# Router bias folded into the logits matmul, later steps for marking and placing, and a shorter unrolled start on ScalarE

## Chip, cores and metric

One core of one Trainium2 chip. The metric is the device time of one execution in microseconds. Three runs of the kernel before gave 1767.22, 1768.94 and 1778.18 us; the median is 1768.94 us.

## What is computed

A graph layer over 6250 nodes of 256 features and 200,000 edges. The part that the change touches is the router of the mixture of experts, which comes after aggregation over the edges:

```
xn = _layernorm(x)
x  = x + gnn(xn, src, dst, ...) + mix(xn, ...)
y  = _layernorm(x)
rh = relu(y @ router_w1 + router_b1)              # 256 -> 128
expert_logits = softmax(rh @ router_w2 + router_b2)   # 128 -> 6
top_w, top_i = top_k(expert_logits, 2)
routing_weights = softmax(top_w)
x  = x + sum over the two chosen experts of routing_weight * expert_mlp(y)
```

The gnn part sums gated rows of x over the edges of each destination: out[dst] += w * xn[src], divided by the sum of w.

## The kernel before

The program is written engine by engine; semaphores order the engines, and each engine runs its own instructions in the order written. It has three large stages: a sort of the 200,000 edge keys with the front of the network beside it (until about 520 us), 49 rounds of aggregation (until about 1383 us), and the experts' layers over lists of tokens (to the end).

**A round.** A round `i` aggregates one block of 128 destination nodes. It has `DENSE_STEPS` = 28 steps `j`, two for each of 14 groups. For a group, VectorE marks two one-hot tables from the edges (`mark_group`, L1783, one instruction for the destinations and one for the sources; it runs two groups ahead), TensorE multiplies them to an adjacency tile (`build`, L1364), ScalarE copies that tile out of PSUM into a ring of two slots (`keep_tile`, L1121), and TensorE multiplies it with the gated rows (`aggregate`, L1382). The results of even and odd rounds lie in two PSUM regions, named `turned` and `front` in the trace; at step 0 of the next round ScalarE copies the finished sums to SBUF (`keep_sums`, L1129), ahead of its copy for the next group.

**The pieces between.** The 128 nodes of the block of round `i` are called tile `n` here. Their normalisation and routing start in round `n + 1` and are spread over the steps of that round and the next by the table `LEAD`: a piece at `LEAD` = 44 stands at step 44 - 28 = 16 of round `n + 2`. On VectorE, pieces stand behind the `mark_group` of the same step. The pieces that matter here:

- `x2` (6): VectorE divides the sums and adds the mixed rows (L1839). The node's row has two slots. So this piece waits until the token rows of an earlier tile have been written (`row_listed`, L1836); in a round `i` that is the tile whose `place` stood in round `i - 1`.
- `logits` (24): TensorE, L1415, into PSUM. `peak` (28): VectorE adds the bias (L1857) and takes the maximum (L1859). `exp` (30): ScalarE (L1109). `probs`, `top`, `index`: VectorE. `top_exp` (42): ScalarE (L1113).
- `marks` (44): VectorE marks the two chosen experts (L1886). `share` (46): the weights of the two (L1877, L1879, L1882). `rank` (46): TensorE, three small matmuls (L1419 to L1421).
- `place` (50): VectorE makes the row numbers in the token lists (L1890, L1891, L1894). GpSimd then copies the node numbers (L848) and issues two indirect DMAs that write the tile's rows into the lists (`list_tokens`, L852), which count up `row_listed`.

**Loops.** TensorE runs rounds 0 and 1 written out, then a loop `Fori(1, 24)` with two rounds in a body, then round 48. VectorE and ScalarE run rounds 0 to 3 written out, then `Fori(2, 24)`, then round 48. After round 48 each engine finishes the last two tiles alone (`pe_alone`, `dve_alone`, `act_alone`); the lists' tails and the experts follow.

ScalarE computes with one set of function tables at a time. The instruction ACT_TABLE_LOAD is not in the source: the build puts it in where the set that is loaded cannot be relied on. The name router_w stands for `router_w2` too and router_b for both biases in the trace; feat_mem holds all small tiles of the router.

## Time and profile before

| what | value |
|---|---|
| median of three runs | 1768.94 us |
| the profiled execution | 1768.94 us |
| its span, first to last instruction | 1766.9 us |
| granted TensorE clock over the span, share of full speed | 0.910 |
| TensorE busy (matmul) | 1447.9 us, 82% |
| VectorE busy | 1346.6 us, 76% |
| ScalarE busy | 803.1 us, 45% |
| GpSimd busy | 744.5 us, 42% |
| instructions in the profile | 40145 |

Times in the rows count from the first instruction. PE is TensorE, PEld its weight loads, DVE VectorE, ACT ScalarE, POOL GpSimd. A busy share is a mean over stages that have different limits, so the rows of one round tell more than the table. TensorE's records overlap each other: for its pace, starts are compared with starts.

### The profile page before, as it was taken

How to read it: one execution, taken by the hardware profiler on the slowest of the kernel's cores; microseconds unless marked ns; L12 is line 12 of the kernel's file. 1: busy time of each engine (PE TensorE's matmuls, PEld its weight loads, DVE VectorE, ACT ScalarE, POOL GpSimd, SP SyncE). 2: the span in 40 equal slices, each digit the busy share in tenths (PEclk: the TensorE clock that was granted, in tenths of full speed). 3: DMA queues.
4: the chain of work that ended last, by engine and by line, in shares of the span. 5: the costliest groups of instructions: out<-in, count | busy, mean ns of one | idle time of the engine just before them, and what ended most of it. 6: DMA issues, size and time to landing. Idle time of an engine off the chain costs nothing.

```text
span 1766.9 us, 40145 instructions
## 1 busy us (share of the span) xinstructions
PE 1447.9 (82%) x12059; PEld 1343.9 (76%) x12059; DVE 1346.6 (76%) x3942; ACT 803.1 (45%) x1957; POOL 744.5 (42%) x723
## 2 busy tenths in 40 slices
PE   0337776745629999999999999999999389999996
PEld 0237666644619999999999999999999379998885
DVE  8944999989986888888787888878788456656554
ACT  1124343425634555555555555555555145555453
POOL 1597566876331222222222222222222333338887
PEclk9867787857769999999999999999999689999998
DMA  7000000002335111101111110111111254433342
GB/s 186 8 0 1 0 1 1 0 1 90 120 91 156 37 48 36 48 33 51 45 36 46 37 48 33 51 39 42 45 38 45 79 167 138 132 107 113 116 122 75
DMA packets 68163, 108.68 MB, mean 62 GB/s; under 512 B 14306, under 2 KB 47849, under 8 KB 67847
## 3 DMA queue, kind: packets, MB, share of 16 engines
q1 hardware_dynamic: 49862, 56.20, 11.6%
q0 software_dynamic: 18240, 51.74, 8.3%
q8 instruction: 29, 0.48, 0.1%
q14 instruction: 32, 0.26, 0.1%
HBM read 52.41 MB, written 57.47 MB: 62 GB/s over the span
## 4 chain that ended last, share of the span: by engine, by line
PE 59%; issue 13%; DVE 10%; POOL 10%; DMA 6%; DVEq 1%; POOLq 0%; ACT 0%; SPq 0%; ACTq 0%
PE turned L1382 18%; PE front L1382 17%; PE turned L1364 8%; DVE sort_mem L1675 6%; POOL acc_mem L763 4%; PE turned L1516 3%; PE front L1516 3%; PE front L1536 3%; POOL acc_mem L765 3%; DMA out_rows<-base 2%; DMA base<-token_lists 2%; PE front L1411 1%; POOL out_rows L935 1%; PE front L1404 1%; PE turned L1509 1%
## 5 line engine op out<-in xcount | busy, mean ns | idle before, releaser
L1783 DVE TENSOR_TENSOR sort_mem<-lane_bf,sort_mem 128x512 bf16<-128x512 bf16 x1372 | 499.1, 407 | 151.9 <-PE turned L1364 133.6
L1121 ACT ACTIVATE a_ring<-turned 128x512 fp32r<-128x512 f32 (+2 forms) x686 | 373.3, 545 | 389.0 <-PE turned L1364 389.0
L1382 PE MATMUL turned<-y_all,a_ring 128*128 128x258 f32 x2450 | 387.0, 296 | 1.4 <-ACT a_ring L1121 1.3
L1382 PE MATMUL front<-y_all,a_ring 128*128 128x258 f32 x2352 | 376.6, 297 | 0.0
L1675 DVE TENSOR_TENSOR sort_mem<-sort_mem 128x320 f32<-128x320 f32 (+2 forms) x568 | 330.1, 644 | 3.0
L1382 PEld LDWEIGHTS turned<-y_all,a_ring 128*128 128x128 f32 x2450 | 317.2, 190 | 6.6 <-ACT a_ring L1121 1.6
L1382 PEld LDWEIGHTS front<-y_all,a_ring 128*128 128x128 f32 x2352 | 305.7, 190 | 4.5
L1364 PE MATMUL turned<-sort_mem 128*128 128x128 bf16 (+1 forms) x2695 | 258.5, 216 | 1.9 <-DVE sort_mem L1783 1.8
L1364 PEld LDWEIGHTS turned<-sort_mem 128*128 128x128 bf16 x2695 | 147.4, 98 | 35.3 <-DVE sort_mem L1783 2.7
L848 POOL COPY feat_mem<-node_id 128x1 int32 (+1 forms) x49 | 8.9, 182 | 326.9 <-DVE list_at L1894 326.9
L2075 DVE COPY acc_mem<-feat_mem 128x1796 f32 x112 | 122.8, 1099 | 23.5 <-issue 23.5
L1321 PE MATMUL turned<-ident,sort_mem 128*128 128x128 f32 x286 | 64.0, 398 | 83.0 <-DVE sort_mem L1675 81.0
L2083 DVE TENSOR_TENSOR base<-front,acc_mem 128x256 f32<-128x256 f32 x108 | 45.8, 424 | 108.0 <-PE front L1536 95.5
L852 POOL DMA_INDIRECT token_lists<-feat_mem,list_at x98 | 99.5, 1015 | 58.3 <-POOL feat_mem L848 41.5
L1321 PEld LDWEIGHTS turned<-ident,sort_mem 128*128 128x128 f32 x286 | 52.5, 209 | 91.0 <-DVE sort_mem L1675 88.5
L1516 PE MATMUL turned<-sort_mem,acc_mem 128*128 128x128 f32 x864 | 115.4, 277 | 1.4 <-DVE acc_mem L2075 1.4
L1516 PE MATMUL front<-sort_mem,acc_mem 128*128 128x128 f32 x864 | 114.1, 275 | 0.0
L763 POOL TENSOR_TENSOR acc_mem<-acc_mem,gath_mem 128x16 f32<-128x16 f32 (+1 forms) x25 | 84.3, 3372 | 69.3 <-ACT acc_mem L1015 69.3
L841 POOL TENSOR_TENSOR feat_mem<-feat_mem,ln_eps 128x1 f32<-128x1 f32 x49 | 15.5, 317 | 231.3 <-DVE feat_mem L1847 231.3
L1536 PE MATMUL front<-acc_mem,sort_mem 128*128 128x256 f32 x432 | 111.2, 380 | 0.5 <-ACT sort_mem L1201 0.5
L1516 PEld LDWEIGHTS turned<-sort_mem,acc_mem 128*128 128x128 f32 x864 | 105.9, 193 | 2.2 <-ACT sort_mem L1195 1.3
L1516 PEld LDWEIGHTS front<-sort_mem,acc_mem 128*128 128x128 f32 x864 | 105.2, 192 | 0.1
(254 smaller groups left out, 2279.0 us busy)
## 6 DMA issues: line engine op xcount, KB each, us to landing
base<-token_lists SPq DMA_DIRECT2D x54, 258.0 KB, 2.9
base<-token_lists SPq DMA_DIRECT2D x54, 130.0 KB, 2.1
gated_rows<-tab_mem SPq DMA_DIRECT2D x49, 128.5 KB, 3.2
late_mem<-mixed_rows SPq DMA_DIRECT2D x49, 128.0 KB, 2.0
mixed_rows<-base SPq DMA_DIRECT2D x12, 512.0 KB, 3.8
feat_mem<-in_L_ffn_expert_w SPq DMA_DIRECT2D x18, 256.0 KB, 5.5
base<-in_x SPq DMA_DIRECT2D x1, 3136.0 KB
base<-in_x SPq DMA_DIRECT2D x1, 2352.0 KB
```

Source lines behind the costliest of these rows:

```text
L763: nc.gpsimd.tensor_tensor(std[:, 0:heads], var[:, 0:heads], half_power[:, 0:heads], ALU.pow).then_inc(S["pool_step"], 1)
L765: nc.gpsimd.tensor_tensor(std_eps[:, 0:heads], std[:, 0:heads], head_eps[:, 0:heads], ALU.add).then_inc(S["pool_step"], 1)
L852: nc.gpsimd.indirect_dma_start(out=token_lists, out_offset=bass.IndirectOffsetOnAxis(ap=list_at[slot][:, k:k + 1], axis=0), in_=token_row[ ...
L1121: nc.scalar.activation(a_ring[:, k % 2, :, :].rearrange("p s n -> p (s n)")[:, 0:width], ps_a[k % 2][:, 0:width], ACT.Copy).then_inc(S["a_ ...
L1321: last = nc.tensor.transpose(turned[:, at:at + P], held[:, at:at + P], ident[:, :])
L1364: last = nc.tensor.matmul(ps_a[k % 2][:, at:at + width], hot_dst[:, k % 2, n // 2, :, n % 2], hot_src[:, k % 2, n // 2, 0:width, n % 2], s ...
L1382: last = nc.tensor.matmul(ps_agg[odd], a_ring[:, k % 2, n, :], y_part(t, part), start=(t == 0 and part == 0), stop=(t == BLOCKS - 1 and pa ...
L1516: last = nc.tensor.matmul(ps[s % 2][:, o, :], wts[:, s % PACK_SLOTS, first:first + P], moving[:, s % 2, h * P:(h + 1) * P], start=(h == 0) ...
L1536: last = nc.tensor.matmul(ps_out[s % 2], hid_2[:, s % 2, h * P:(h + 1) * P], wts[:, s % PACK_SLOTS, at:at + DIM], start=(h == 0), stop=(h ...
L1675: nc.vector.tensor_tensor(outs[t], lower, upper, ops[t]).then_inc(sorted_half[half], 1)
L1783: nc.vector.tensor_tensor(hot[:, k % 2, 0:pairs, 0:lanes, :], lane_bf[:, 0:lanes, :].unsqueeze(1).broadcast_to([P, pairs, lanes, 2]), edge ...
L2075: nc.vector.tensor_copy(wts[:, s % PACK_SLOTS, :], flat_packs[:, bass.ds(at, PACK)]).then_inc(S["wts_ready"], 1)
```

## The change

The router's second bias is no longer added by VectorE: it is kept as one row and added by a second matmul into the same PSUM region (a row of ones times the bias row). VectorE takes the maximum straight from PSUM, and the exponential on ScalarE reads PSUM. With that the semaphore `route_step` counts 9 steps for a tile instead of 10. Three steps of `LEAD` move four later: `marks` 44 to 48, `rank` 46 to 50, `place` 50 to 54; `share` stays at 46 and now stands ahead of `marks`, whose wait becomes one for the last of the share's steps. ScalarE writes out rounds 0 and 1 only, and its loop takes rounds 2 and 3 too.

```diff
-            peak=28, exp=30, probs=37, top=40, top_exp=42, index=43, marks=44, share=46, rank=46, place=50)
+            peak=28, exp=30, probs=37, top=40, top_exp=42, index=43, share=46, marks=48, rank=50, place=54)
-        router_w2, router_b2 = sb("router_w2", [P, EXPERTS]), sb("router_b2", [P, EXPERTS])
+        router_w2, router_b2 = sb("router_w2", [P, EXPERTS]), sb("router_b2", [1, EXPERTS])
-            sp.dma_start(router_b2[:, :], a["L0_ffn_router_b2"].partition_broadcast(P)).then_inc(S["small_loaded"], 16)
+            sp.dma_start(router_b2[:, :], a["L0_ffn_router_b2"].rearrange("(o e) -> o e", o=1)).then_inc(S["small_loaded"], 16)
...
-                    nc.scalar.activation(exp_l[:, :], logits[:, :], ACT.Exp, bias=logit_max[:, 0:1],
+                    nc.scalar.activation(exp_l[:, :], ps_l, ACT.Exp, bias=logit_max[:, 0:1],
...
             act_round(0, 0, 0, mixing=True)
-            for i in range(1, 4):
-                act_round(i, i % 2, i // 2)
-            with nc.scalar.Fori(2, FULL // 2) as q:
+            act_round(1, 1, 0)
+            with nc.scalar.Fori(1, FULL // 2) as q:
                 for odd in range(2):
                     act_round(2 * q + odd, odd, q)
...
                 if j == LEAD["logits"]:
                     pe.wait_ge(S["router_ready"], n + 1)
-                    nc.tensor.matmul(ps_l, router_hid, router_w2[:, :], start=True, stop=True).then_inc(S["logits_ps"], 1)
+                    nc.tensor.matmul(ps_l, router_hid, router_w2[:, :], start=True, stop=False)
+                    nc.tensor.matmul(ps_l, ones[0:1, :], router_b2[:, :], start=False, stop=True).then_inc(S["logits_ps"], 1)
...
                 if j == LEAD["peak"]:
                     dve.wait_ge(S["logits_ps"], n + 1)
-                    nc.vector.tensor_tensor(logits[:, :], ps_l, router_b2[:, :], ALU.add).then_inc(S["route_step"], 1)
-                    dve.wait_ge(S["route_step"], links + 1)
-                    nc.vector.tensor_reduce(logit_max[:, :], logits[:, :], AX.X, ALU.max, negate=True).then_inc(S["logit_max_ready"], 1)
+                    nc.vector.tensor_reduce(logit_max[:, :], ps_l, AX.X, ALU.max, negate=True).then_inc(S["logit_max_ready"], 1)
...
                 if j == LEAD["marks"]:
-                    dve.wait_ge(S["route_step"], links + 6)
+                    dve.wait_ge(S["route_step"], links + 8)
```

On ScalarE, at the head of its loop over pairs of rounds, the order before is this (L1164 is the loop, L1129 `keep_sums`, L1121 `keep_tile`):

```order
L1164 UNCONDITIONAL_BRANCH
L1164 ISA
L1128 ISA
L1129 ACTIVATE sort_mem<-front 128x257
L1118 REGISTER_ALU
L1121 ACTIVATE a_ring<-turned 128x256
```

And in the changed kernel, where the loop is L1163 and takes in rounds 2 and 3:

```order
L1163 UNCONDITIONAL_BRANCH
L1163 ISA
L1128 ISA
L1129 ACT_TABLE_LOAD
L1129 ACTIVATE sort_mem<-front 128x257
L1118 REGISTER_ALU
L1121 ACTIVATE a_ring<-turned 128x256
```

A table load now stands inside the body, behind the wait of `keep_sums` for TensorE (L1128) and ahead of its copy. Before, the only load of the rounds stood at L1109 in the written-out round 2.

On VectorE, in the odd round of the loop's body, the order before, from the second group ahead of `place` to the end of the body (L1890 to L1894 are `place`, L1770 makes the next table of edges):

```order
L1783 TENSOR_TENSOR sort_mem<-lane_bf,sort_mem 128x512 x2
L1890 TENSOR_TENSOR list_rank<-front,routed 128x12
L1891 TENSOR_TENSOR chosen_sum<-chosen_sum,routed 128x12
L1892 REGISTER_ALU
L1894 TENSOR_REDUCE list_at<-list_rank 128x2
L1768 REGISTER_ALU
L1770 CAST sort_mem<-turned 128x256
L1779 REGISTER_ALU
L1783 TENSOR_TENSOR sort_mem<-lane_bf,sort_mem 128x512
L1783 TENSOR_TENSOR sort_mem<-lane_bf,sort_mem 128x2x128
L1779 REGISTER_ALU
L1783 TENSOR_TENSOR sort_mem<-lane_bf,sort_mem 128x512
```

And now:

```order
L1770 CAST sort_mem<-turned 128x256
L1779 REGISTER_ALU
L1783 TENSOR_TENSOR sort_mem<-lane_bf,sort_mem 128x512
L1783 TENSOR_TENSOR sort_mem<-lane_bf,sort_mem 128x2x128
L1779 REGISTER_ALU
L1783 TENSOR_TENSOR sort_mem<-lane_bf,sort_mem 128x512
L1783 TENSOR_TENSOR sort_mem<-lane_bf,sort_mem 128x2x128
L1888 TENSOR_TENSOR list_rank<-front,routed 128x12
L1889 TENSOR_TENSOR chosen_sum<-chosen_sum,routed 128x12
L1890 REGISTER_ALU
L1892 TENSOR_REDUCE list_at<-list_rank 128x2
```

`place` moved behind two more groups of marks, to the last thing in the round. On TensorE, the end of the odd round in the changed kernel (L1381 is `aggregate`, L1363 `build`, L1419 to L1421 `rank`, L1414 and L1415 the logits):

```order
L1363 MATMUL turned<-sort_mem 128x128 x4
L1417 REGISTER_ALU
L1419 MATMUL front<-routed,feat_mem 128x12
L1420 MATMUL front<-chosen_sum,feat_mem 128x12
L1421 MATMUL front<-list_base,feat_mem 128x12
L1373 REGISTER_ALU
L1381 MATMUL front<-y_all,a_ring 128x258 x8
L1357 REGISTER_ALU
L1363 MATMUL turned<-sort_mem 128x128 x3
L1414 MATMUL front<-router_w,feat_mem 128x6
L1415 MATMUL front<-router_b,ones 128x6
```

The three matmuls of `rank` stood two groups earlier, and the last row is new.

## Rows read from the trace of the kernel before

**Rows 1.** Windows: stretch, length, busy PE, PEld, DVE, ACT, POOL; clock, DMA, GB/s.
```profile
1000.00:1270.00 270.00, 269.34 (x2585) 254.79 (x2583) 218.67 (x862) 140.23 (x323) 69.33 (x103) 1.00 0.12 43
```

**Rows 2.** Timeline, a round's last groups and the next one's first: start, length, idle before.
```profile
1016.03 0.41 PE L1364 MATMUL turned<-sort_mem 128*128 128x128 bf16 x4
...
1017.30 0.34 PE L1364 MATMUL turned<-sort_mem 128*128 128x128 bf16 x3
...
1018.73 0.29 PE L1364 MATMUL turned<-sort_mem 128*128 128x64 bf16 x4
...
1019.95 0.39 ACT L1129 ACTIVATE sort_mem<-front 128x257 f32<-128x257 f32 x1 [0.51 <-PE front L1382]
...
1020.23 0.38 ACT L1121 ACTIVATE a_ring<-turned 128x256 fp32r<-128x256 f32 x1
1020.36 0.29 PE L1364 MATMUL turned<-sort_mem 128*128 128x64 bf16 x4
1020.66 0.74 PE L1382 MATMUL turned<-y_all,a_ring 128*128 128x258 f32 x4
```

**Rows 3.** Timeline, round 2: the only table load of the rounds.
```profile
572.54 0.38 ACT L1121 ACTIVATE a_ring<-turned 128x256 fp32r<-128x256 f32 x1 [0.18 <-PE turned L1364]
...
572.95 1.28 ACT L1109 ACT_TABLE_LOAD   x1
...
574.24 0.30 ACT L1109 ACTIVATE feat_mem<-feat_mem 128x6 f32<-128x6 f32 x1
...
575.17 1.23 PE L1382 MATMUL turned<-y_all,a_ring 128*128 128x258 f32 x8 [0.98 <-ACT a_ring L1121]
```

**Rows 4.** Timeline, place, listing and the next x2, from odd into even round.
```profile
1015.64 0.17 DVE L1894 TENSOR_REDUCE list_at<-list_rank 128x2 uint32<-128x12 f32 x1
...
1017.68 0.63 DVE L1783 TENSOR_TENSOR sort_mem<-lane_bf,sort_mem 128x512 bf16<-128x512 bf16 x2 [0.57 <-PE turned L1364]
1018.39 0.98 POOL L852 DMA_INDIRECT token_lists<-feat_mem,list_at  x1 [0.31 <-issue]
...
1022.75 0.48 DVE L1839 SCALAR_TENSOR_TENSOR feat_mem<-sort_mem,feat_mem,late_mem 128x256 f32<-128x256 f32 x1
...
1024.66 0.40 PE L1364 MATMUL turned<-sort_mem 128*128 128x128 bf16 x4
```

**Rows 5.** Timeline, the same, from even into odd round.
```profile
1032.98 0.17 DVE L1894 TENSOR_REDUCE list_at<-list_rank 128x2 uint32<-128x12 f32 x1
...
1034.74 0.63 DVE L1783 TENSOR_TENSOR sort_mem<-lane_bf,sort_mem 128x512 bf16<-128x512 bf16 x2
1035.68 0.96 POOL L852 DMA_INDIRECT token_lists<-feat_mem,list_at  x1 [0.30 <-issue]
...
1041.96 0.40 PE L1364 MATMUL turned<-sort_mem 128*128 128x128 bf16 x4
```

**Rows 6.** Timeline, the one round in which x2 waited for the listing.
```profile
1192.20 1.04 POOL L852 DMA_INDIRECT token_lists<-feat_mem,list_at  x1 [2.16 <-issue]
...
1195.87 0.49 DVE L1839 SCALAR_TENSOR_TENSOR feat_mem<-sort_mem,feat_mem,late_mem 128x256 f32<-128x256 f32 x1 [1.08 <-DMA token_lists<-feat_mem,list_at]
...
1197.39 0.41 PE L1364 MATMUL turned<-sort_mem 128*128 128x128 bf16 x4 [0.60 <-DVE sort_mem L1783]
...
1198.72 0.41 PE L1364 MATMUL turned<-sort_mem 128*128 128x128 bf16 x4
```

**Rows 7.** Timeline, behind the last round: tile 47's marks, its listing, tile 48's x2.
```profile
1383.75 0.36 DVE L1886 TENSOR_SCALAR routed<-lane,feat_mem 128x6 bf16<-128x6 f32 x2
...
1387.27 0.96 POOL L852 DMA_INDIRECT token_lists<-feat_mem,list_at  x1 [0.30 <-issue]
1390.27 0.48 DVE L1839 SCALAR_TENSOR_TENSOR feat_mem<-sort_mem,feat_mem,late_mem 128x256 f32<-128x256 f32 x1 [4.98 <-DMA token_lists<-feat_mem,list_at]
```

**Rows 8.** Groups by line, 860 to 1270 us (24 rounds): busy us, mean ns.
```profile
L1421 PE MATMUL front<-list_base,feat_mem 1*128 1x12 bf16 x23 | 4.0, 176 | 0.0
...
L1857 DVE TENSOR_TENSOR feat_mem<-front,router_b 128x6 f32<-128x6 f32 x24 | 3.7, 156 | 0.0
```

More of the change, by code:

```diff
@@ L428, in gps_layer @@
         to_lane, round_up, round_down = (in_front(1) for _ in range(3))
-        den, stats, mean_var, rstd, logit_max, logits, exp_l = (after(n) for n in (2, 6, 2, 2, 1, EXPERTS, EXPERTS))
+        den, stats, mean_var, rstd, logit_max, exp_l = (after(n) for n in (2, 6, 2, 2, 1, EXPERTS))
         exp_sum, top, top_i, top_f, top_w = after(2), after(8), after(8).bitcast(U32), after(2), after(3)
@@ L526, in gps_layer @@
         X_PARTS = ((0, 21), (21, BLOCKS))
-        N_NORM, N_ROUTE = 4, 10
+        N_NORM, N_ROUTE = 4, 9
         X2_LINK = 3
@@ L1862, in route @@
                     nc.vector.reciprocal(exp_sum[:, 1:2], exp_sum[:, 0:1]).then_inc(S["route_step"], 1)
-                    dve.wait_ge(S["route_step"], links + 2)
+                    dve.wait_ge(S["route_step"], links + 1)
                     nc.vector.tensor_scalar(probs[:, 0:EXPERTS], exp_l[:, :], exp_sum[:, 1:2], None, ALU.mult).then_inc(S["route_step"], 1)
                 if j == LEAD["top"]:
-                    dve.wait_ge(S["route_step"], links + 3)
+                    dve.wait_ge(S["route_step"], links + 2)
                     dve.nop().then_inc(S["slot_free"], 1)
                     nc.vector.max(top[:, :], probs[:, :]).then_inc(S["route_step"], 1)
-                    dve.wait_ge(S["route_step"], links + 4)
+                    dve.wait_ge(S["route_step"], links + 3)
                     nc.vector.tensor_tensor(top_w[:, 0:1], top[:, 1:2], top[:, 0:1], ALU.subtract).then_inc(S["top_diff_ready"], 1)
@@ L1872, in route @@
                 if j == LEAD["index"]:
-                    dve.wait_ge(S["route_step"], links + 5)
+                    dve.wait_ge(S["route_step"], links + 4)
                     nc.vector.tensor_copy(top_f[:, :], top_i[:, 0:2]).then_inc(S["route_step"], 1)
@@ L1877, in route @@
                     nc.vector.tensor_scalar(top_w[:, 2:3], top_w[:, 1:2], 1.0, None, ALU.add).then_inc(S["route_step"], 1)
-                    dve.wait_ge(S["route_step"], links + 7)
+                    dve.wait_ge(S["route_step"], links + 6)
                     nc.vector.reciprocal(row_shares[slot][:, 0:1], top_w[:, 2:3]).then_inc(S["route_step"], 1)
                 if j == LEAD["share"] + 1:
-                    dve.wait_ge(S["route_step"], links + 8)
+                    dve.wait_ge(S["route_step"], links + 7)
                     nc.vector.tensor_tensor(row_shares[slot][:, 1:2], top_w[:, 1:2], row_shares[slot][:, 0:1], ALU.mult).then_inc(S["route_step"], 1)
                 if j == LEAD["marks"]:
-                    dve.wait_ge(S["route_step"], links + 6)
+                    dve.wait_ge(S["route_step"], links + 8)
                     for k in range(TOP):
```

## The prediction

> **What bounds the kernel now.** I read the windows first, to see which engine has no room in the rounds: of 270 us TensorE is busy for 269.34, at a granted clock of 1.00 (the 2.4 GHz level), VectorE for 218.67, ScalarE for 140.23 and GpSimd for 69.33 [rows 1]. So a round lasts as long as TensorE's stream, and everything that I charge has to show up as a delay of that stream; work on the other engines is free as long as nobody is late for TensorE. The table of idle times says that nobody is: one row of the timeline has TensorE waiting for VectorE [rows 6], one waiting for ScalarE [rows 3]. But "nobody is late" is not "there is cover". So I then read the timeline of a single round for two chains that come back to TensorE, and measured how much cover each has.
>
> The first is at the head of a round. ScalarE waits for the last multiplication of the old round, copies the sums at 1019.95, then the next tile at 1020.23 for 0.38 us, that is until 1020.61; TensorE's multiplication with that tile starts at 1020.66 [rows 2]. Its work before that, a build of four small matmuls, started at 1020.36 and is modelled to last 0.29 us, to 1020.65; if it really ended sooner, TensorE waits here already, and the modelled end hides it. So the cover is 0.04 us or less.
>
> The second is the listing of tokens. `x2` may not start before the rows of the tile whose `place` stood in the round before have landed. From the start of the second indirect DMA to `x2` it took 3.00 us where `x2` was certainly waiting behind the rounds [rows 7] and 3.67 us in the other such case [rows 6]. In an ordinary pair of rounds that DMA starts at 1018.39, so the rows are there by about 1021.39, and `x2` starts at 1022.75: a cover of 1.36 us [rows 4]. In the other kind of round the same sum from 1035.68 gives 1038.68 [rows 5].
>
> **Part 1: the bias as a matmul.** VectorE loses an instruction of 156 ns [rows 8] and its hand-over. It isn't the bound, so I count nothing; it only makes VectorE's chain to `x2` shorter, and that chain now ends in the DMA anyway. TensorE gains a matmul of fp32 with one row and 6 columns in each of rounds 1 to 48. The existing logits matmul gives its price: from build to build it takes 1.27 us with four small matmuls and no logits, and 1.43 us with three and the logits [rows 2]; 0.16 us more, plus the 0.05 of the small matmul that is missing, is 0.2 us. Bounds for the new one: 0, since only one row of weights is loaded, and 0.35 us, two passes of the bf16 matmul with one row at 176 ns [rows 8]. I take 0.2 us. The exponential from PSUM, and one row of biases in place of 128 in the load at the start, I count at nothing: both stand beside work that is longer.
>
> **Part 2: ScalarE's loop.** With rounds 2 and 3 inside the loop, the body begins without the exponential's table being certain, and the order shows the table load in the body, behind the wait for TensorE and ahead of the copy of the sums. It runs 23 times, in rounds 2, 4, ... 46. A load takes 1.28 us [rows 3]. In round 2 of the kernel before it stood at a place with some cover and still cost TensorE 0.98 us [rows 3]; at its new place the cover is 0.04 at most [rows 2], so I charge 1.28 us each. The trace has no load of a set that is loaded already. Bounds: 0, if that is recognised, and 1.31, the row plus the 0.03 us that the load waited for the end of the activation ahead of it (572.54 + 0.38 = 572.92, load at 572.95). I take the row.
>
> Here the Trainium skill speaks against the change: its page "ScalarE: Activation LUTs", section "What ACT_TABLE_LOAD costs", gives some 1.28 us for the load and another 1.38 for a drain, 2.66 in all. By it a load would cost twice what I charge. The load's own length agrees with the trace; of the drain this trace shows 0.03 us ahead of the load and nothing behind it, as the exponential starts at 574.24. The measurement decides, and the page's figure is only named as a rival.
>
> **Part 3: `place` four steps later.** `marks` and `rank` keep their distance of two steps and stay ahead of `place`, so TensorE does not wait for them. But `place` moves behind two more groups, whose marks wait for TensorE. It can start only after the marks at 1017.68: 0.63 us for these, 0.15 for its first instruction, so the last one starts at about 1018.46 where it now does at 1015.64: 2.8 us later [rows 4]. In the other round: 1034.74 + 0.78 = 1035.52 instead of 1032.98, 2.54 us later [rows 5]. GpSimd has nothing queued that it would pass; the window's gathers stand behind the listing and move with it. Both delays are above the cover, so `x2` now waits in every round, and what is queued behind `x2` on VectorE is the marks that TensorE needs next. Rows 6 are this very case, once, in the kernel before: `x2` at 1195.87 gave a build at 1197.39, 1.52 us behind it, and the next one 1.33 behind that.
>
> - Odd into even round: 1018.39 + 2.8 + 3.0 = 1024.19 for `x2`, build at 1025.71 in place of 1024.66: 1.05 us, and 0.05 to 0.08 at the next build: 1.1 us.
> - Even into odd round: 1035.68 + 2.54 + 3.0 = 1041.22, build at 1042.74 in place of 1041.96: 0.78 + 0.08 = 0.86 us.
>
> Bounds: with 3.67 us for the landing each is 0.67 us more; below, nothing, if the wait does not bind after all (the first rival). I take 3.0, since all 23 other waits of the stretch in which rows 6 lie were too short to show.
>
> **The parts do not add.** The matmul and the table load both stand between the group that releases the last marks and the build behind `x2`. In that time the DMA goes on. So of a round only the larger counts:
>
> - Rounds 4 to 46, even, 22 of them: 1.28 + 0.2 = 1.48 against 1.1 for the listing: 1.48 each, 32.6 us.
> - Rounds 3 to 47, odd, 23 of them: 0.2 against 0.86: 0.86 each, 19.8 us.
> - Round 1: 0.2. Round 2: 1.28 + 0.2 less the old 0.98: 0.5. Round 48, no load: 1.1. Together 1.8 us.
> - Behind the rounds, the last two tiles run as one chain. `marks` now stands behind the three instructions of `share`, of some 0.2 us each with their hand-overs; before, only the marks at 1383.75 were on it [rows 7]. 0.6 us for each of two tiles; the new matmul and the removed add cancel there but for 0.1: 1.3 us.
>
> The sum is 55.5 us. The profiled execution took 1768.94 us (span 1766.9, 2.0 around it) and is itself the median of the three runs: 1768.9 + 55.5 = 1824.4 us, so I say 1824. The experts' stage is untouched. I see no reason for the clock to move: the stretch of rows 1 holds the stall of rows 6 and is at 1.00.
>
> **Rivals.**
>
> - *The listing keeps its cover.* The delay of `place` is taken up on the way, the load and the matmul remain: 23 x 1.28 - 0.98 + 48 x 0.2 + 1.3 = 39.3 us, 1808 us. For it: only one `x2` in the stretch waits now. Against: 2.5 to 2.8 us of delay on 1.36 of cover.
> - *Reloading the same table is free.* One load remains; 22 even rounds and round 48 fall back to 1.1, odd ones stay: 23 x 1.1 + 19.8 + 0.7 + 1.3 = 47.1 us, 1816 us. For it: all loads in the trace change the set. Against: nothing in the trace shows that the chip looks.
> - *The load costs double.* ScalarE is empty for as long again as the row of the load says: 23 x 1.28 = 29.4 us more, 1854 us. Against it: 0.03 us in rows 3. This is what the page of the Trainium skill on ScalarE, named above, would make of it.
> - *Not slower: VectorE sets the pace, not TensorE.* Then taking the add and its hand-over, 0.2 us, out of 48 rounds gives 9.6 us back, and the steps moved later only even out its load: 1759 us. It would hold from the point where TensorE, without its modelled ends, has more than 0.2 us of slack at each build, and where both chains above have cover I misread. Against it: 269.34 of 270 us busy, and the 0.60 us that TensorE lost at once in rows 6.
>
> **How the numbers follow.** Forecast 0.70, listing covered 0.12, reload free 0.08, load double 0.06, VectorE's pace 0.04. The second and third lie below the forecast by 16 and 8 us and belong in the range; the fourth is left out above. Upward, the landing at 3.67 in odd rounds would add 15 us: 1839. So 1806 to 1838. One per cent of this kernel, 17.7 us, is about what a measurement can tell from no change; only the last rival lies within it or below: faster 0.01, same 0.03, slower 0.96.
>
> **What would show it.** In the changed kernel's trace: 23 loads at L1129, each 1.28 us, starting some 0.05 us behind TensorE's last multiplication of the odd round; TensorE idle for about 1.3 us behind each, released by the copy into `a_ring`; `x2` (L1839) waiting for the listing's DMA in nearly all rounds from 3 to 48; TensorE idle for 0.6 to 0.8 us in odd rounds only, released by the marks; a pair of rounds 1.48 + 0.86 = 2.3 us longer. No wait in even rounds beyond the load would show the covering right. The prediction is wrong if the loads are missing or shorter, if `x2` doesn't wait, or if TensorE loses both terms in one round.

## The result and the profile after

The changed kernel takes 1832.47 us (median of four runs, 1824.58 to 1840.27) against 1768.08 us (1766.48 to 1778.18, four runs) of the kernel before: a ratio of 1.0362 with a 95% interval of 1.0325 to 1.0397, so it is 64.4 us slower. The forecast was 1824.0, in a range of 1806 to 1838. The profiled execution took 1826.64 us, its span is 1824.9 us, and its mean granted clock is 0.912 (0.910 before).

First the windows of the changed kernel, the same stretch and columns as [rows 1]:

```profile
1000.00:1270.00 270.00, 258.03 (x2427) 242.15 (x2427) 202.31 (x786) 138.28 (x307) 64.87 (x97) 1.00 0.11 41
```

The clock is at its 2.4 GHz level as before. TensorE has got 2427 matmuls done where it did 2585, and it stands idle for 12 us where it stood for 0.66. Who it waits for is in the page's groups of the changed kernel (busy us, mean ns of one, then the idle time ahead of them and who ended it):

```profile
L1381 PE MATMUL turned<-y_all,a_ring 128*128 128x258 f32 x2450 | 388.9, 296 | 30.0 <-ACT a_ring L1121 30.0
...
L1363 PE MATMUL turned<-sort_mem 128*128 128x128 bf16 (+1 forms) x2695 | 259.0, 217 | 8.4 <-DVE sort_mem L1783 7.5
```

30.0 us of waiting for ScalarE's copy, 7.5 for VectorE's marks: 37.5 us, where the kernel lost 61 in the rounds. The rest is no idle time in the records: the new matmul is work, some 18 us of it by the run b3 below, and the modelled ends of the matmuls cover a few us of waiting. So I measured the rounds by starts instead: from the first build of a round to the first build of the next, over rounds 3 to 47 (the build is L1364 before and L1363 after). All later tables are made the same way.

| us | before | after | difference |
|---|---|---|---|
| all 49 rounds, first build to last | 848.9 | 909.8 | +60.9 |
| an even round, mean | 17.13 | 18.88 | +1.75 |
| an odd round, mean | 17.30 | 18.21 | +0.90 |
| behind the rounds, to the experts' first transpose | 41.6 | 44.3 | +2.8 |
| the experts' stage, to the end of the span | 346.0 | 339.6 | -6.4 |

The last line is no effect of the change: that stage lay between 338.7 and 346.0 us in the 13 profiled kernels, which all have the same code there, and before was the longest. Without it the lines above give 63.7 us (60.9 + 2.8), near the 64.4 of the medians. The stage ahead of the rounds, which the change does not touch either, varies too: the first build starts at 530.5 us before and 531.1 after, and between 524.6 and 536.0 in the 13 profiles. The rounds repeat far better: in h1 below, whose rounds should be those of the kernel before, they differ from them by 0.6 us. So what a part costs is read from the rounds, always against the one profile of the kernel before, and the medians of whole runs stand beside it.

The head of an even round, in the timeline of the changed kernel (start, length, idle before); the counterpart of [rows 2]:

```profile
1054.17 0.29 PE L1363 MATMUL turned<-sort_mem 128*128 128x64 bf16 x4
1054.30 0.73 PE L1381 MATMUL turned<-y_all,a_ring 128*128 128x258 f32 x4
1054.45 1.28 ACT L1129 ACT_TABLE_LOAD   x1 [0.49 <-PE front L1381]
...
1054.87 0.29 PE L1363 MATMUL turned<-sort_mem 128*128 128x64 bf16 x4
...
1055.74 0.39 ACT L1129 ACTIVATE sort_mem<-front 128x257 f32<-128x257 f32 x1
1056.02 0.66 ACT L1121 ACTIVATE a_ring<-turned 128x256 fp32r<-128x256 f32 x2
...
1056.45 0.76 PE L1381 MATMUL turned<-y_all,a_ring 128*128 128x258 f32 x4 [1.29 <-ACT a_ring L1121]
1057.05 0.40 PE L1363 MATMUL turned<-sort_mem 128*128 128x128 bf16 x4
```

The load starts when the old round's last multiplication is done, both copies stand behind it, and TensorE has nothing to do from 1055.16 to 1056.45. From the build at 1054.87 to the next at 1057.05 it takes 2.18 us. Before it was 0.89: from 1020.36 in [rows 2] to the build behind them in the same timeline,

```profile
1021.25 0.40 PE L1364 MATMUL turned<-sort_mem 128*128 128x128 bf16 x4
```

The difference is 1.29 us, the load's own 1.28 to within 0.01.

The listing of the same round in the same timeline, the counterpart of [rows 4]:

```profile
1052.52 0.17 DVE L1892 TENSOR_REDUCE list_at<-list_rank 128x2 uint32<-128x12 f32 x1
...
1055.27 1.18 POOL L852 DMA_INDIRECT token_lists<-feat_mem,list_at  x1 [0.30 <-issue]
...
1058.38 0.48 DVE L1839 SCALAR_TENSOR_TENSOR feat_mem<-sort_mem,feat_mem,late_mem 128x256 f32<-128x256 f32 x1
...
1059.21 0.41 PE L1363 MATMUL turned<-sort_mem 128*128 128x128 bf16 x4
```

`place` is late, but in this round neither `x2` nor the build behind it has a wait in its brackets: while TensorE stood behind the table load, the rows landed. (By the records `x2` waited 0.13 us here, too short to be printed; over the 22 even rounds it is 0.40 us by the mean.) And the odd round that follows, the counterpart of [rows 5]:

```profile
1074.03 0.96 POOL L852 DMA_INDIRECT token_lists<-feat_mem,list_at  x1 [0.30 <-issue]
...
1077.16 0.48 DVE L1839 SCALAR_TENSOR_TENSOR feat_mem<-sort_mem,feat_mem,late_mem 128x256 f32<-128x256 f32 x1 [1.26 <-DMA token_lists<-feat_mem,list_at]
...
1078.68 0.40 PE L1363 MATMUL turned<-sort_mem 128*128 128x128 bf16 x4 [0.32 <-DVE sort_mem L1783]
```

No load here, so the listing binds. Over the whole kernel, what `x2`'s engine waited for, from the view of line L1839:

```profile
its engine sat idle before it (us, times) until:
  DMA token_lists<-feat_mem,list_at: 41.8, 42
```

42 of 49 where there were 2 before, and 41.8 us of waiting, 8.7 of it in the even rounds from 3 to 47 and 27.3 in the odd ones. It cost TensorE far less: a wait on VectorE counts only as far as TensorE's marks come late by it.

### The profile page after: what moved, and what is told of

It is laid out like the page before. It is cut to its first block, busy times and chain, and to the rows that moved or that the text cites. A ratio compares the mean times of both kernels' runs of the same rounds, so it can differ in the third digit from the quotient of the medians.

```text
span 1824.9 us, 40304 instructions
## 1 busy us (share of the span) xinstructions
PE 1475.7 (81%) x12157; PEld 1366.7 (75%) x12157; DVE 1342.9 (74%) x3893; ACT 827.0 (45%) x1979; POOL 729.7 (40%) x723
## 4 chain that ended last, share of the span: by engine, by line
PE 52%; issue 16%; DVE 13%; POOL 9%; DMA 7%; ACT 1%; DVEq 1%; POOLq 1%; SPq 0%; ACTq 0%
PE turned L1381 15%; PE front L1381 13%; PE turned L1363 7%; DVE sort_mem L1675 7%; POOL acc_mem L763 4%; DMA token_lists<-feat_mem,list_at 4%; PE turned L1516 4%; PE front L1516 4%; PE front L1536 3%; POOL acc_mem L765 2%; DVE sort_mem L1783 1%; PE front L1410 1%; PE turned L1509 1%; DVE sort_mem L1683 1%; DMA gath_mem<-in_dst 1%
## 5 line engine op out<-in xcount | busy, mean ns | idle before, releaser
L1121 ACT ACTIVATE a_ring<-turned 128x512 fp32r<-128x512 f32 (+2 forms) x686 | 371.0, 545 | 425.5 <-PE turned L1363 425.5
L1381 PE MATMUL turned<-y_all,a_ring 128*128 128x258 f32 x2450 | 388.9, 296 | 30.0 <-ACT a_ring L1121 30.0
L1381 PE MATMUL front<-y_all,a_ring 128*128 128x258 f32 x2352 | 378.2, 297 | 0.1
L1381 PEld LDWEIGHTS turned<-y_all,a_ring 128*128 128x128 f32 x2450 | 317.6, 190 | 35.7 <-ACT a_ring L1121 32.9
L1381 PEld LDWEIGHTS front<-y_all,a_ring 128*128 128x128 f32 x2352 | 306.0, 190 | 5.5
L1363 PE MATMUL turned<-sort_mem 128*128 128x128 bf16 (+1 forms) x2695 | 259.0, 217 | 8.4 <-DVE sort_mem L1783 7.5
L1363 PEld LDWEIGHTS turned<-sort_mem 128*128 128x128 bf16 x2695 | 147.8, 98 | 47.5 <-DVE sort_mem L1783 14.1
L852 POOL DMA_INDIRECT token_lists<-feat_mem,list_at x98 | 103.9, 1061 | 58.3 <-POOL feat_mem L848 41.5
L763 POOL TENSOR_TENSOR acc_mem<-acc_mem,gath_mem 128x16 f32<-128x16 f32 (+1 forms) x25 | 90.3, 3612 | 79.5 <-ACT acc_mem L1015 79.5
L935 POOL DMA_INDIRECT first_shares<-base x54 | 54.3, 1005 | 106.9 <-DVE base L2085 106.9
```

What stands on the lines that cost most here:

```text
L763: nc.gpsimd.tensor_tensor(std[:, 0:heads], var[:, 0:heads], half_power[:, 0:heads], ALU.pow).then_inc(S["pool_step"], 1)
L852: nc.gpsimd.indirect_dma_start(out=token_lists, out_offset=bass.IndirectOffsetOnAxis(ap=list_at[slot][:, k:k + 1], axis=0), in_=token_row[ ...
L935: nc.gpsimd.indirect_dma_start(out=to, out_offset=id_of(s), in_=tok[:, s, X2_AT:X2_AT + DIM], in_offset=None, bounds_check=last_row, oob_i ...
L1121: nc.scalar.activation(a_ring[:, k % 2, :, :].rearrange("p s n -> p (s n)")[:, 0:width], ps_a[k % 2][:, 0:width], ACT.Copy).then_inc(S["a_ ...
L1363: last = nc.tensor.matmul(ps_a[k % 2][:, at:at + width], hot_dst[:, k % 2, n // 2, :, n % 2], hot_src[:, k % 2, n // 2, 0:width, n % 2], s ...
L1381: last = nc.tensor.matmul(ps_agg[odd], a_ring[:, k % 2, n, :], y_part(t, part), start=(t == 0 and part == 0), stop=(t == BLOCKS - 1 and pa ...
```

## The experiments

The three theories that had to be told apart: (A) the parts cover each other, a round pays the larger one only; (B) they add; (C) one part does it all. And each price had to be measured alone. All ratios are to the runs of the kernel before on the same chip.

### Undoing one part of the change

**e1_no_load**: the changed kernel with ScalarE's rounds 1 to 3 written out again, so without the loads in the loop.

```diff
-            act_round(1, 1, 0)
-            with nc.scalar.Fori(1, FULL // 2) as q:
+            for i in range(1, 4):
+                act_round(i, i % 2, i // 2)
+            with nc.scalar.Fori(2, FULL // 2) as q:
```

> The changed kernel with ScalarE's loop as before (rounds 1 to 3 written out), so that no table load stands in the loop; bias matmul and late steps stay. Theory (waits of one round cover each other): even rounds fall from 1.75 us above the kernel before only to 1.1, because the wait for the listing, hidden behind the load until now, comes out; odd rounds stay at 0.90; in all some 49 us above the kernel before, 15 less than the changed kernel. Rival (each part adds): the whole of the loads goes, 28.8 us, which leaves some 36 us above the kernel before, and even rounds at 0.45.

Measured: 1827.06 us (1825.35 to 1830.08), ratio 1.0339 (1.0298 to 1.0381): 60 us over before where the change costs 64. Of 23 loads one is left, at its old place in round 2 (L1109); the rounds last 909.4 us in place of 909.8, and next to nothing has come back. The timeline of an even round says where it went:

```profile
1052.68 1.18 POOL L852 DMA_INDIRECT token_lists<-feat_mem,list_at  x1 [0.30 <-issue]
...
1055.89 0.48 DVE L1840 SCALAR_TENSOR_TENSOR feat_mem<-sort_mem,feat_mem,late_mem 128x256 f32<-128x256 f32 x1 [1.15 <-DMA token_lists<-feat_mem,list_at]
...
1057.41 0.40 PE L1364 MATMUL turned<-sort_mem 128*128 128x128 bf16 x4 [0.66 <-DVE sort_mem L1784]
```

The same `x2` that waited 0.13 us beside the load now waits 1.15 us. (B) falls. But I had expected 49 us, so the wait for the listing is larger than its 1.1 us in the sum.

**e2_lead_back**: the changed kernel with the old steps.

```diff
-            peak=28, exp=30, probs=37, top=40, top_exp=42, index=43, share=46, marks=48, rank=50, place=54)
+            peak=28, exp=30, probs=37, top=40, top_exp=42, index=43, marks=44, share=46, rank=46, place=50)
-                    dve.wait_ge(S["route_step"], links + 8)
+                    dve.wait_ge(S["route_step"], links + 5)
```

> The changed kernel with marks, rank and place at their steps before (44, 46, 50). Theory: x2 waits for no listing; odd rounds fall to 0.41 us (the bias matmul alone), even ones stay at 0.41 + 1.29 = 1.70; in all 48 x 0.41 + 28.8 = 48.5, some 49 us above the kernel before. If the wait for the listing is also what makes the changed kernel's runs differ by 20 us, they differ by less here. Rival (each part adds): the listing's whole 0.86 and 1.1 us go, 45 us, which leaves some 19 us.

Measured: 1814.73 us (1806.07 to 1818.96), ratio 1.0277 (1.0231 to 1.0322): 48 us over before. `x2` waits once, behind the rounds. Even rounds take 18.77 us, only 0.1 less than in the changed kernel; odd ones 17.71, half a microsecond less. So in even rounds the later steps cost next to nothing, as the load stands there anyway. Odd rounds keep 0.41 us over before, with no load and no listing in them: that is the matmul, and it is twice what I had charged. (C) falls here: without the steps, 46.5 of the 60.9 us in the rounds are still lost. My expectation also asked whether the wait for the listing is what spreads the runs of the changed kernel over 16 us. Nothing speaks for it: e1, which keeps the wait, lies within 5 us and e2, which has none, within 13, on four runs each.

**e3_bias_dve**: the new steps and the new loop, with the bias added by VectorE as before (the wait for the marks is `links + 9` then).

> The changed kernel with the bias added by VectorE as before; late steps and the loop with the load stay. Theory: the matmul's 0.41 us goes in even rounds only (1.30 left); in odd rounds the listing's wait fills it up (0.86 to 0.90 stays); some 51 us above the kernel before. Rival (each part adds): 48 x 0.41 = 20 us go, 44 us above.

Measured: 1830.18 us (1824.66 to 1835.43), ratio 1.035 (1.0301 to 1.0398): 64 us over before, where I had expected 51. The rounds take 911.1 us, 1.3 more than with the matmul. Taking it out of the whole gives nothing back: the listing wait takes its place in both kinds of round.

### One part of the change alone

**b1_lead_only**: the kernel before with the later steps.

```diff
-            peak=28, exp=30, probs=37, top=40, top_exp=42, index=43, marks=44, share=46, rank=46, place=50)
+            peak=28, exp=30, probs=37, top=40, top_exp=42, index=43, share=46, marks=48, rank=50, place=54)
-                    dve.wait_ge(S["route_step"], links + 6)
+                    dve.wait_ge(S["route_step"], links + 9)
```

> The kernel before with the three steps four later and nothing else. Theory: x2 waits in every round from 3 to 48; even rounds 1.1 us longer, odd ones 0.86; with 1 us behind the rounds some 47 us above the kernel before, and its runs differ more than those of the kernel before. Rival (the listing keeps its cover): within 3 us of the kernel before.

Measured: 1837.92 us (1826.2 to 1845.11), ratio 1.0404 (1.0337 to 1.0471); the rounds take 911.7 us, 62.8 over before, and the medians differ by 71. This part alone costs as much as the whole change; I had expected 47. `x2` and the build behind it, in the timeline of an even round:

```profile
1017.08 1.10 POOL L852 DMA_INDIRECT token_lists<-feat_mem,list_at  x1 [0.30 <-issue]
...
1020.49 0.48 DVE L1839 SCALAR_TENSOR_TENSOR feat_mem<-sort_mem,feat_mem,late_mem 128x256 f32<-128x256 f32 x1 [1.75 <-DMA token_lists<-feat_mem,list_at]
...
1022.01 0.41 PE L1364 MATMUL turned<-sort_mem 128*128 128x128 bf16 x4 [1.27 <-DVE sort_mem L1783]
```

From the second DMA to `x2` it is 3.41 us here, not the 3.00 of [rows 7]; from `x2` to the build 1.52, exactly as in [rows 6]. By medians over the rounds, measured from the last build of the old round, the DMA comes as late as forecast (3.88 us in even rounds, against 1.10 before: 2.78 later, 2.8 forecast; odd 2.51, forecast 2.54). The landing is what I had too short: 3.41 and 3.30 us to `x2` by the medians, where the sum had 3.00. With these the sum gives 1.5 us for an even round instead of 1.1, and 1.16 for an odd one instead of 0.86; measured are 1.62 (the median round 1.50, as a few even rounds are longer) and 1.14. 22 x 1.62 + 23 x 1.14 = 61.9 us of the 62.8.

**b2_load_only**: the kernel before with ScalarE's shorter start alone (the edit of e1, the other way).

> The kernel before with ScalarE's loop from round 2 on and nothing else. Theory: 23 loads, each on the way from TensorE's last multiplication of a round to its second one of the next: even rounds 1.29 us longer, odd ones the same, 23 x 1.29 - 0.98 = 28.7 us above the kernel before. Rival (a load of the table that is loaded already is cheap): 0 to 3 us above. Rival (the load costs double): 58 us above.

Measured: 1798.67 us (1794.03 to 1801.7), ratio 1.0188 (1.0144 to 1.0233); the rounds take 877.3 us, 28.4 over before, and the medians differ by 31.8. Expected were 28.7. In the page's groups, and once in the timeline:

```profile
L1129 ACT ACT_TABLE_LOAD x23 | 29.5, 1283 | 11.3 <-PE front L1381 11.3
```

```profile
1039.05 1.28 ACT L1129 ACT_TABLE_LOAD   x1 [0.49 <-PE front L1381]
1040.34 0.39 ACT L1129 ACTIVATE sort_mem<-front 128x257 f32<-128x257 f32 x1
```

The copy starts 0.01 us behind the load. Even rounds are 1.25 us longer, odd ones the same within 0.02. Neither a free reload nor a doubled one is left.

**b3_matmul_only** and **b4_matmul_128**: the bias matmul alone (both other parts undone), and the same with a bias kept on all 128 partitions and the identity in place of the row of ones. `ident` times that tile is the same sum, but takes 128 rows.

```diff
-                    nc.tensor.matmul(ps_l, ones[0:1, :], router_b2[:, :], start=False, stop=True)
+                    nc.tensor.matmul(ps_l, ident[:, :], router_b2[:, :], start=False, stop=True)
```

> The kernel before with the bias as a second matmul from one row, maximum and exponential from PSUM, and nothing else. Theory after the profile: 0.41 us a round, 20 us above the kernel before. Rival, the price of the prediction: 0.2 us a round, 10 us above.

> As the one before, but the bias matmul has all 128 rows: the identity as weights and the bias on every partition. Theory (what costs is the step from 128 rows to one and back): 0.2 us a round, 10 us above the kernel before. Rival (any further matmul of fp32 costs 0.41 here): 20 us above.

Measured: b3 1786.35 us (1776.01 to 1790.34), ratio 1.0105 (1.0071 to 1.0139), rounds +18.1 us, even +0.40 and odd +0.41. b4 1775.4 us (1763.86 to 1784.38), ratio 1.0055 (1.0028 to 1.0082), rounds +10.1 us, even +0.21 and odd +0.22. The logits and the bias in b3's timeline:

```profile
1045.48 0.30 PEld L1415 LDWEIGHTS front<-router_w,feat_mem 128*128 128x128 f32 x2
1045.54 0.34 PE L1415 MATMUL front<-router_w,feat_mem 128*128 128x6 f32 x2
...
1045.80 0.29 PEld L1416 LDWEIGHTS front<-router_b,ones 1*128 1x128 f32 x2
1045.80 0.38 PE L1416 MATMUL front<-router_b,ones 1*128 1x6 f32 x2
1046.11 0.67 PEld L1382 LDWEIGHTS turned<-y_all,a_ring 128*128 128x128 f32 x5
```

And in b4's:

```profile
1040.95 0.30 PEld L1415 LDWEIGHTS front<-router_w,feat_mem 128*128 128x128 f32 x2
1041.00 0.34 PE L1415 MATMUL front<-router_w,feat_mem 128*128 128x6 f32 x2
1041.17 0.30 PEld L1416 LDWEIGHTS front<-router_b,ident 128*128 128x128 f32 x2
1041.19 0.37 PE L1416 MATMUL front<-router_b,ident 128*128 128x6 f32 x2
...
1041.39 0.67 PEld L1382 LDWEIGHTS turned<-y_all,a_ring 128*128 128x128 f32 x5
```

Logits to bias 0.26 against 0.19 us, bias to the next weight load 0.31 against 0.20: the small matmul costs on both its sides. The records themselves are hardly different (0.38 and 0.37). In the kernel before, the next weight load follows the logits directly:

```profile
1051.85 0.34 PE L1415 MATMUL front<-router_w,feat_mem 128*128 128x6 f32 x2
1052.02 0.42 PEld L1382 LDWEIGHTS front<-y_all,a_ring 128*128 128x128 f32 x3
```

That is 0.17 us, against 0.57 in b3 and 0.39 in b4. So 0.40 and 0.22 us are added between these two starts, which is all that a round of b3 and b4 has lost: nothing is left for the maximum and the exponential, which read PSUM in both kernels. A row of one is the dearer form.

### How far the steps could have moved

**d1_two_steps**: the kernel before with `marks`, `rank` and `place` only two steps later.

```diff
-            peak=28, exp=30, probs=37, top=40, top_exp=42, index=43, marks=44, share=46, rank=46, place=50)
+            peak=28, exp=30, probs=37, top=40, top_exp=42, index=43, marks=46, share=46, rank=48, place=52)
```

> The kernel before with marks, rank and place two steps later instead of four (46, 48, 52; share stays behind marks). Theory (cover of 1.3 us at x2, then 0.4 to 0.9 us at the build behind it): place comes some 1.6 us later in the odd round and 1.3 in the even one, x2 waits a few tenths in some rounds, and that is covered at the build: rounds 0 to 0.1 us longer, 0 to 5 us above the kernel before. Rival (the wait costs in proportion to the steps): half of what four steps cost, 30 us above.

Measured: 1774.46 us (1766.79 to 1785.3), ratio 1.0055 (1.003 to 1.0081); the rounds take 853.7 us, 4.9 over before, 0.13 and 0.15 a round. What `x2`'s engine waited for:

```profile
  DMA token_lists<-feat_mem,list_at: 31.9, 39
```

39 waits and 31.9 us of them on VectorE, for 4.9 us on TensorE. By the medians the second DMA starts 1.60 us later ahead of even rounds, as expected, and 1.76 ahead of odd ones, where I had 1.3. The cover of some 1.4 us ahead of `x2`, with a little slack of the marks behind it, takes nearly all of that. So the first two steps are nearly free, and the next two cost 58 us in the rounds. The rival by which the cost grows in proportion to the steps (some 30 us for half of them) falls.

### Getting the table in place ahead of the loop, and a faster kernel

**h1_loop_early_exp**: the short start of b2, with one exponential over a single column ahead of round 0, where ScalarE waits for nothing of the rounds.

```diff
+            nc.scalar.activation(warm[:, :], root_power[:, :], ACT.Exp)
             act.wait_ge(S["lanes_ready"], 2)
```

> The kernel before with ScalarE's loop from round 2 on, as in the run with the load alone, and one exponential of a single column ahead of round 0, in ScalarE's 18 us of idle time, which brings the exponential's table in before any loop. Theory (the load stands in the loop because the loop is entered with another table, and only the load costs): no load in the rounds at all, even and odd rounds as in the kernel before, round 2 without its 0.98 us: 1 us below the kernel before. Rival (the shorter written-out part itself costs): 29 us above as with the loop alone.

Measured: 1763.91 us (1757.73 to 1774.92), ratio 0.9989 (0.9967 to 1.0011), which is no difference clear of noise; the rounds take 0.6 us less than before, where 1 was expected. In the groups of its rounds there is one load, at the new line:

```profile
L1159 ACT ACT_TABLE_LOAD x1 | 1.3, 1283 | 0.0
```

The short loop costs nothing then: what cost 28 us was not the loop's size, but that it was entered with a set that its body could not rely on.

**g1_swap**: the kernel before, with ScalarE's copy of the next tile ahead of the copy of the sums at a round's head.

```diff
-                    if j == 0 and (not isinstance(i, int) or i):
-                        keep_sums(i, odd, not isinstance(i, int) or i > 1)
                     if j % 2 == 0 and not (last and j // 2 + 1 == A_GROUPS):
                         keep_tile(i, j // 2 + 1)
+                    if j == 0 and (not isinstance(i, int) or i):
+                        keep_sums(i, odd, not isinstance(i, int) or i > 1)
```

> The kernel before with ScalarE's two copies at the head of a round exchanged: the next tile first, then the old round's sums. Theory (the way from TensorE's last multiplication over both copies back to TensorE has no cover): the tile is there 0.28 us sooner, TensorE gains what it waited for, 0.15 us of it, in each of 48 rounds: 7 us below the kernel before. Rival (this wait is only an effect of modelled ends): no difference. The sums come 0.28 us later to VectorE, which does not need them at once.

Measured: 1762.57 us (1754.74 to 1771.5), ratio 0.9971 (0.9942 to 1.0). The head of a round in g1's timeline:

```profile
1022.88 0.38 ACT L1121 ACTIVATE a_ring<-turned 128x256 fp32r<-128x256 f32 x1 [0.63 <-PE turned L1364]
1023.16 0.38 ACT L1129 ACTIVATE sort_mem<-front 128x257 f32<-128x257 f32 x1
...
1023.18 0.29 PE L1364 MATMUL turned<-sort_mem 128*128 128x64 bf16 x4
...
1023.32 0.75 PE L1382 MATMUL turned<-y_all,a_ring 128*128 128x258 f32 x4
```

From the build to the multiplication it takes 0.14 us; in [rows 2] it is 1020.36 to 1020.66, 0.30. TensorE did wait there, 0.16 us in each round, with nothing in its brackets, because the modelled end of the build reached over it. Of the 0.15 us a round won here, odd rounds give 0.10 back within their first seven groups and even rounds 0.03, so the rounds win 4.3 us and not 7. Over whole runs the interval reaches 1, so this is shown by the rounds alone.

**g2_swap_early**: g1 and h1's early exponential together, with the long start.

> The kernel before with both the exchange of ScalarE's two copies at a round's head and the early exponential. Theory: the 4 us that the exchange gave in its trace, and the 0.98 us of round 2: 5 us below the kernel before. Rival: no difference.

Measured: 1762.44 us (1758.48 to 1769.13, 12 runs) against 1767.10, ratio 0.9976 (0.9963 to 0.9988); the rounds take 843.4 us, 5.5 less than before. Its rounds are the shortest of all, and its interval lies below 1; 4.7 us is all the same less than half a per cent.

## Why the prediction was right, and where its terms were off

The rounds, one row for each kernel (us over the kernel before):

| | all rounds | an even round | an odd round |
|---|---|---|---|
| steps alone (b1) | +62.8 | +1.62 | +1.14 |
| load alone (b2) | +28.4 | +1.25 | +0.02 |
| matmul alone (b3) | +18.1 | +0.40 | +0.41 |
| sum of the three | +109.3 | +3.27 | +1.57 |
| steps and matmul (e1) | +60.5 | +1.63 | +1.04 |
| steps and load (e3) | +62.2 | +1.62 | +1.12 |
| load and matmul (e2) | +46.5 | +1.64 | +0.41 |
| all three (after) | +60.9 | +1.75 | +0.90 |

- **What bounds the kernel: right.** TensorE's stream did, and every loss is a delay of it. The head of a round had no cover; it had less than the 0.04 us that I allowed, since TensorE already waited 0.16 (g1).
- **The table load: right.** 23 loads of 1283 ns at L1129; b2's rounds are 28.4 us longer, where 23 x 1.28 less the old 0.98 was 28.5. The Trainium skill, in "ScalarE: Activation LUTs", section "What ACT_TABLE_LOAD costs", gives 2.66 us with a drain for a switch to another set. The load's own length agrees with the trace. The load in the rounds that does change the set is that of [rows 3], and there the trace shows some 0.02 us ahead of the load, 0.01 behind it and no drain. With ScalarE held for twice the row's length b2 would have cost 28.7 + 29.4, some 58 us; the measurement decides for 28.4. In b2's loop the set that is loaded is the one that the body left there, and each load takes its full 1283 ns all the same.
- **Parts that do not add: right, and it is what saves the forecast.** Of 109 us of single prices the change pays 61. Each of the three could be taken out of an even round with hardly any gain (e1, e2, e3: 18.76, 18.77 and 18.75 us against 18.88). The load and the matmul together (1.64, in e2) and the listing wait (1.62, in b1) happen to be equally long. The covering is not quite complete: with the listing behind them even rounds pay 1.75 and not 1.64, so 0.11 us of it reaches TensorE. In odd rounds the listing alone binds; there the matmul is covered.
- **The bias matmul: the term that was mis-sized for the change.** Charged with 0.2 us and bounded by 0.35, it costs 0.41 (b3). The bound came from a bf16 matmul of one row and the price from a fp32 matmul of 128 rows; for the latter form 0.21 is right (b4), and an fp32 matmul of one row stood in no row. It is the largest part of the miss: the rounds were charged 32.6 + 19.8 + 1.8 = 54.2 us and cost 60.9. 22 even rounds at 1.75 instead of 1.48 are 5.8 us of that, 23 odd ones at 0.90 instead of 0.86 another 1.0. Of the 0.27 us of an even round the matmul is 0.2 and the listing that shows through 0.11, less the 0.03 by which the load came out shorter (1.25 in b2).
- **The listing wait: right in its place and its mechanism, too small alone.** In the changed kernel it was charged 0.86 in odd rounds and cost 0.90. Alone it costs 1.62 and 1.14 (b1) where 1.1 and 0.86 stood, as the time from the second DMA to `x2` was 3.3 to 3.4 us instead of 3.00. My upper bound of 3.67 held these medians, though not every round (up to 3.78 in b1). In the change the error is hidden: in even rounds the load covers it nearly whole, and in odd rounds the landing came at the 3.0 us that I had taken. That is luck as far as the number goes, since nothing in my working said why the landing should be 3.0 there and 3.3 in b1. The error is seen in e1, e3 and b1, which I put 11 to 24 us too low, and not in the result. Why the landing takes 0.3 us longer in b1 than in the odd rounds of the changed kernel (there the records give 3.0 by the median) is only in part seen: no other queue's packets lie in that time, but GpSimd's second DMA instruction itself lasts 1.16 us by the mean in b1's odd rounds and 0.96 in those of the changed kernel, and the last packet of the listing ends 2.58 us behind its start against 2.45. Over all 13 profiles that instruction lasts 0.97 us where VectorE works less than 0.7 us beside it and 1.08 where it works more than 1.1. Whether VectorE's marks hold it up was not tried, and the cause stays open.
- **Behind the rounds:** charged with 1.3 us, it took 2.8. In b1 it is 2.2, in b3 1.1.
- **The sum:** 6.7 us of the rounds and 1.5 behind them are the 8.2 us by which the sum was low. The median is 8.5 over the predicted time, inside the range.
- **The rivals.** That the listing keeps its cover (39 us) falls with b1; that reloading is free and that it costs double fall with b2; that VectorE sets the pace falls with b3, which takes an instruction off VectorE and becomes slower. Most signs named beforehand came out: 23 loads, `x2` waiting in 42 of the tiles, TensorE idle behind it in odd rounds, and in even rounds hardly a wait beyond the load (0.11 us). The idle time of odd rounds was less than the 0.6 to 0.8 us named, 0.32 in the row shown. TensorE works on the matmul for 0.41 of the 0.90 us, while the listing goes on; of the 0.49 left a modelled end covers some, as in b1's odd rounds, where 0.89 of 1.14 us is recorded as idle.

## What to carry to other kernels

Before a step is moved later, write down its cover, from when its result is there to when it is asked for: here 1.4 us of cover made two steps nearly free and the next two cost 58 us. Waits that stood in parallel in the same stretch cost about their longest here, not their sum, so removing one shows little until the others are gone, and the price of each must be measured with the others absent. And where a loop's body needs a function table, let the code ahead of the loop have loaded it already, with one small activation if need be: here the build else put a load into the body, on every pass.

## What the hardware showed that I had not expected

An fp32 matmul of one row and six columns, set between matmuls of 128 rows, costs TensorE 0.41 us; with 128 rows the same sum costs 0.21. The weights of one row load in no longer time (183 ns by the mean against 192 for 128 rows), which agrees with the Trainium skill, "TensorE: Matmul & The Clock Gate", section "LDWEIGHTS (loading the stationary operand)": a load's length goes by the columns, not by the rows. What differs is when the first load starts: in b4 0.02 us ahead of its matmul and 0.17 behind the logits' start, in b3 with its matmul and 0.26 behind, and once more at the way back to 128 rows. That a change in the number of rows keeps a weight load from being taken ahead fits these rows; it was not tried with other sizes, so it is argued and not shown.

GpSimd's second indirect DMA of a tile's rows needed between 3.0 and 3.4 us by the medians from its start until the waiting `x2` followed (single ones from 2.87 to 4.22), in kernels that issue it in the same way. One that is on the path should be charged with the upper end.
